# Ten splits of weights made on GpSimd instead of VectorE at the start of a kernel's second half

### What is the reference?

```python
x = x + jnp.tanh(g_xattn[0]) * _L0_xattn_ref(_layernorm(x), ctx_4096, ctx_4096)        # first half
x = x + jnp.tanh(g_ffn[0]) * _L0_ffn_ref(_layernorm(x), ...)                           # first half
x = x + jnp.tanh(g_xattn[1]) * _L1_xattn_ref(ctx_4096, _layernorm(x), ctx_4096)        # second half
x = x + jnp.tanh(g_ffn[1]) * _L1_ffn_ref(_layernorm(x), W1, b1, A1, B1, p_scores)      # second half

def _L1_xattn_ref(k, q, v):            # 16 batches, 128 channels, 1024 positions
    scores = jnp.einsum('bcn,bcm->bnm', k, q) / jnp.sqrt(jnp.float32(k.shape[1]))
    return jnp.einsum('bnm,bcm->bcn', jax.nn.softmax(scores, axis=-1), v)

def _L1_ffn_ref(x, W, b, A, B, p_scores):
    z = jnp.einsum('bsd,od->bso', x, W) + b
    u = jnp.einsum('bsd,edr->ebsr', x, A)
    m = jnp.einsum('ebsr,ero,e->bso', u, B, p_scores)
    gamma = jnp.minimum(0.5 * norm(z) / (norm(m) + 1e-6), 1.0)
    return z + gamma * m
```

### What does the change do?

The ten subtractions that make the low parts leave DVE's list and join POOL's. DVE had one at the end of each of the ten tiles; POOL has one at the end of its turn, behind the normalisation of the next tile and whatever else that turn holds. The loads, ACT's high parts and the waits for the semaphores stay.

```diff
@@ gpsimd
+            def split(n):
+                pool.wait_ge(stage_hi, n + 1)
+                nc.gpsimd.tensor_tensor(SPLITS[n][2], staged(n), SPLITS[n][1].bitcast(FP),
+                                        ALU.subtract).then_inc(stage_lo, 1)
...
                     if n == 4 and more:
                         q_low(b + 1, 1 - s)
+                    if fixed(b, 2) and splits_in(b, n):
+                        split(splits_in(b, n)[0])
                 if more:
                     normalise(b + 1, 0)
+                if fixed(b, 2) and splits_in(b, TILES - 1):
+                    split(splits_in(b, TILES - 1)[0])
@@ vector
-            def split(n):
-                dve.wait_ge(stage_hi, n + 1)
-                nc.vector.tensor_tensor(SPLITS[n][2], staged(n), SPLITS[n][1].bitcast(FP),
-                                        ALU.subtract).then_inc(stage_lo, 1)
...
-                    if fixed(b, 2) and splits_in(b, n):
-                        split(splits_in(b, n)[0])
```

### Where does the old version spend its time?

How to read it: one execution, slowest core, us unless ns; L and a number is a source line. 1 busy time by engine, 2 the same in 40 slices (tenths; PEclk the granted TensorE clock), 3 DMA queues, 4 the chain that set the end, 5 groups by cost and what they waited for, 6 DMA issues and landing times.

```text
span 1337.3 us, 23580 instructions
## 1 busy us (share of the span) xinstructions
PE 1235.7 (92%) x7408; PEld 1108.7 (83%) x7408; DVE 963.4 (72%) x2275; ACT 728.0 (54%) x1449; POOL 598.1 (45%) x583
## 2 busy tenths in 40 slices
PE   3589999999999998569999999999999999999976
PEld 2468888888888887458999999999899999999965
DVE  3788888888888885378577667766876686678641
ACT  5755566656655531256565555565655565556431
POOL 2565555556565543244345334534453444345310
PEclk9799999999999999789999999999999999999997
DMA  6422333432322311332011111110111011101000
GB/s 226 126 71 87 98 96 111 126 89 86 86 86 86 100 43 48 128 111 91 28 41 64 32 36 58 47 47 31 63 47 47 31 63 47 47 31 64 1 17 31
DMA packets 42683, 92.64 MB, mean 69 GB/s; under 512 B 4752, under 2 KB 22288, under 8 KB 42640
## 3 DMA queue, kind: packets, MB, share of 16 engines
q1 hardware_dynamic: 42640, 92.11, 21.8%
HBM read 62.67 MB, written 16.78 MB: 59 GB/s over the span
## 4 chain that ended last, share of the span: by engine, by line
PE 41%; DVE 10%; issue 4%; ACT 2%; POOL 0%; DVEq 0%; DMA 0%; POOLq 0%; ACTq 0%
PE ps_t L1561 6%; PE ps_f L84 6%; PE ps_f L86 6%; PE ps_f L85 6%; PE ps_o L84 3%; PE ps_o L86 3%; PE ps_o L85 3%; DVE neg_row_max L1382 3%; PE ps_s L84 3%; PE ps_s L85 3%; PE ps_s L86 3%; DVE probs_t_lo L1396 2%; DVE bn L1348 1%; DVE x L1404 1%; DVE y_t_lo L1409 1%
## 5 line engine op out<-in xcount | busy, mean ns | idle before, releaser
L1155 POOL TENSOR_SCALAR probs<-probs,row_inv,tanh_gates 128x1024 f32<-128x1024 f32 x128 | 153.7, 1201 | 228.9 <-DVE row_inv L1389 223.8
L1243 ACT ACTIVATE probs_t_hi<-ps_t 128x512 fp32r<-128x512 f32 x256 | 138.6, 595 | 119.1 <-PE ps_t L1561 119.0
L1382 DVE TENSOR_REDUCE neg_row_max<-ps_s 128x1 f32<-128x1024 f32 x128 | 155.6, 1216 | 61.6 <-PE ps_s L86 61.3
L1234 ACT ACTIVATE probs<-ps_s,neg_row_max 128x1024 f32<-128x1024 f32 x128 | 143.3, 1120 | 58.8 <-DVE neg_row_max L1382 58.8
L1396 DVE TENSOR_TENSOR probs_t_lo<-ps_t,probs_t_hi 128x512 fp32r<-128x512 f32 x256 | 163.9, 682 | 9.8 <-ACT probs_t_hi L1243 9.7
L84 PE MATMUL ps_o<-probs_t_hi,v_t_lo 128*128 128x256 f32 x512 | 152.7, 298 | 4.0 <-DVE x L1404 4.0
L1561 PEld LDWEIGHTS ps_t<-ident,probs 128*128 128x128 f32 x1024 | 116.8, 140 | 44.3 <-POOL probs L1155 16.8
L1561 PE MATMUL ps_t<-ident,probs 128*128 128x128 f32 x1024 | 138.1, 276 | 15.3 <-DVE probs_t_lo L1396 8.3
L86 PE MATMUL ps_o<-probs_t_hi,v_t_hi 128*128 128x256 f32 x512 | 145.5, 284 | 0.0
L85 PE MATMUL ps_o<-probs_t_lo,v_t_hi 128*128 128x256 f32 x512 | 145.4, 284 | 0.0
L84 PE MATMUL ps_f<-a_w_hi,y_t_lo 128*128 128x384 f32 x384 | 134.4, 350 | 3.8 <-ACT ps_f L1277 1.7
(11 more groups left out here) (213 smaller groups left out, 3277.6 us busy)
## 6 DMA issues: line engine op xcount, KB each, us to landing
x_ln<-in_x SPq DMA_DIRECT2D x16, 512.0 KB, 3.5
ctx<-in_ctx SPq DMA_DIRECT2D x16, 512.0 KB, 5.2
x_res<-in_x SPq DMA_DIRECT2D x16, 512.0 KB, 6.2
x_dram<-x SPq DMA_DIRECT2D x16, 512.0 KB, 5.3
x2in<-x_dram SPq DMA_DIRECT2D x16, 512.0 KB, 3.2
ctx_stage<-in_ctx SPq DMA_DIRECT2D x16, 512.0 KB, 4.1
ctx_stage<-in_ctx_t SPq DMA_DIRECT2D x16, 512.0 KB, 3.7
out<-z SPq DMA_DIRECT2D x16, 512.0 KB, 2.7
```

The source lines that it names most:

```text
L1155: nc.gpsimd.tensor_scalar(pr[n % 2][:, :], pr[n % 2][:, :], rinv[:, n:n + 1], tg[:, 0:1], ALU.mult, ALU.mult).then_inc(prob_r, 1)
L1234: nc.scalar.activation(pr[n % 2][:, :], ps_s[n % 2][:, :], ACT.Exp, bias=nmx[:, n:n + 1], accum_out=rsum[:, n:n + 1]).then_inc(exp_r, 1)
L1243: nc.scalar.activation(pth[g % 2][:, 4 * h:4 * h + 4, (n % GT) * P:(n % GT + 1) * P], ps_t[h][:, :].rearrange("p (k t) -> p k t", t=P), AC ...
L1382: nc.vector.tensor_reduce(nmx[:, n:n + 1], ps_s[n % 2][:, :], AX.X, ALU.max, negate=True).then_inc(max_r, 1)
```

### How long did it take before?

| what | value |
|---|---|
| median of 3 runs (lowest to highest) | 1338.82 us (1338.69 to 1342.55) |
| the profiled execution: time, span | 1339.07 us, 1337.3 us |
| busy over the span: PE, DVE, ACT, POOL | 92%, 72%, 54%, 45% |
| transposes of a tile over the span (L1561, PE) | 138.1 us for 128 tiles |
| row maximum (L1382, DVE), mean | 1216 ns |
| low part of half a tile (L1396, DVE), mean | 682 ns |
| the ten splits on DVE (L1457), first and last start | 569.0 us, 620.9 us |
| row maxima that open the first and close the last of the ten tiles with a split, starts | 564.49 us, 622.08 us |

### Faster or slower?

The kernel needs nearly the same time, 0.46% less.

The changed kernel takes 1333.4 us (median of 7 runs, 1331.76 to 1335.19) against 1339.42 us (7 runs, 1337.0 to 1342.55) before: a ratio of 0.9954 with a 95% interval of 0.9944 to 0.9965, or 6.0 us less. The span of its profiled execution is 1331.5 us, against 1337.3 us.

The account below looks back on a forecast made before the run. It took the ring over DVE and ACT, not PE, to bound the ten tiles; gains of 1.2 us in four, 0.6 in four and nothing in two, about 7 us in all, gave 1332 us, between 1327 and 1338.

Parts of the forecast that it names:

- a ring: Plain tile before: row maximum, exponentials, high part on ACT, low part on DVE, next row maximum; 5.0 us with handovers.
- The mechanism: Low part leaves the DVE and ACT ring, so DVE goes on to the next row maximum while ACT still copies.
- PE is not the limit where the change acts: Waits from 550 to 650 us: 9.1% for low parts on DVE, 6.8% for high parts on ACT, not PE.
- POOL's low part costs 2.38 us: The subtraction on POOL takes 2.38 us, read from the context's low part of the same shape.
- On POOL the low part makes a new ring of 3.9 us a plain tile: Low part ahead of the normalisation of the tile after: about 7.8 us over two tiles, 3.9 a tile.
- The ten tiles gain about 7 us: Of 57.6 us: four plain tiles gain about 1.2 each, four with values' low part 0.6 each, two heavy ones nothing.
- The gain reaches the end whole: Everything behind the ten tiles follows PE at its own pace, so the about 7 us should arrive whole.
- The way to the other side: POOL's 2.38 us delays a normalisation, PE idles, clock stays at 0.59 longer: near 1344 us; chance of slower 0.09.

### Why was the prediction right?

The main cause of the gain is that the change broke a ring. In the kernel before DVE kept its order: the low part of a weight waited for ACT's high part, and the next row maximum stood behind it, so that row maximum, exponentials, high part and low part followed one another and a plain tile took 5.0 us. With the ten low parts left on DVE and only put behind the next row maximum, the kernel took 1329.74 us against 1340.24 us, DVE as busy as before (963.2 us against 963.4 us), a plain tile at 3.7 us. So neither POOL nor a lighter DVE is needed for the gain, and the change reached 6.0 us where this reached 10.5 us. In the profiled pair the change gained 5.8 us: 4.3 us in the opening of the second half (from its first row maximum to that of tile 7 of batch 1), where the ring was, and 2.3 us in the end of the kernel, which isn't shown to be the change's; the stretch between them lost 1.0 us, and the second half began 0.3 us earlier.

The mechanism was forecast right. That the time came out within 2 us of the forecast is in part luck, as the sum shows.

- *PE is not the limit where the change acts.* Right. With extra matmuls that held the clock at 1.00 in the kernel before, its plain tiles still took 4.6 to 5.0 us and its opening 76.9 us against 77.2 us.
- *POOL's low part costs 2.38 us.* It took 2.38 us, against 1.23 us for an undisturbed one on DVE. The Trainium skill, GPSIMD Engine Reference, section 4.1, says that an elementwise operation with two inputs is about 2 times slower there; the trace agrees with 1.9.
- *On POOL the low part makes a new ring of 3.9 us a plain tile.* Two tiles measured 3.69 and 3.84 us, a good size; POOL's four plain turns, from the start of one normalisation to the next, took 5.53, 3.53, 4.00 and 3.71 us. What bounds the short ones is PE's own work as well: with the subtractions cut to one column a tile took 3.70 us with PE busy throughout.
- *The ten tiles gain about 7 us: 1.2 us in each of four plain ones, 0.6 us in each of four that also make a low part of the values, nothing in the two that also make the low part of the context or of q.* This sum was too high. Between the row maxima that open the first and close the last of the ten tiles, the time went from 57.6 us to 49.8 us, but the row maximum is DVE's mark, and DVE had run ahead. PE waits for POOL's normalisations, and by their starts the ten turns went from 57.6 us to 53.2 us, 4.3 us less. POOL's timeline has the normalisations that open the first turn and the one behind the last, first in the kernel before, then in the changed one:

```profile
564.76 1.19 POOL L1155 TENSOR_SCALAR probs<-probs,row_inv,tanh_gates 128x1024 f32<-128x1024 f32 x1 [0.24 <-DVE row_inv L1389]
...
622.34 1.19 POOL L1155 TENSOR_SCALAR probs<-probs,row_inv,tanh_gates 128x1024 f32<-128x1024 f32 x1 [1.36 <-DVE row_inv L1389]
```

```profile
564.92 1.19 POOL L1160 TENSOR_SCALAR probs<-probs,row_inv,tanh_gates 128x1024 f32<-128x1024 f32 x1 [0.24 <-DVE row_inv L1398]
...
618.16 1.19 POOL L1160 TENSOR_SCALAR probs<-probs,row_inv,tanh_gates 128x1024 f32<-128x1024 f32 x1
```

The turns by kind, all in us:

| turns of POOL | before | changed | gain | gain forecast | low parts cut to one column |
|---|---|---|---|---|---|
| four plain | 20.96 | 16.77 | 4.2 | 4.8 | 16.19 |
| four with a low part of the values | 22.19 | 21.20 | 1.0 | 2.4 | 16.46 |
| two with the low part of the context or of q | 14.43 | 15.27 | -0.8 | 0 | 10.97 |

The terms that were mis-sized are those of the turns in which POOL has other work. The forecast set POOL's busy time, about 7 us, against the 6.9 us of the tile with the context's low part, and left out that POOL waits in that turn: 2.0 us for ACT's high part of the context, behind which the new low part stands with all of its 2.34 us. This turn went from 7.39 to 8.80 us. The kernel before, then the changed one:

```profile
581.93 1.20 POOL L1155 TENSOR_SCALAR probs<-probs,row_inv,tanh_gates 128x1024 f32<-128x1024 f32 x1 [4.64 <-DVE row_inv L1389]
...
589.32 1.19 POOL L1155 TENSOR_SCALAR probs<-probs,row_inv,tanh_gates 128x1024 f32<-128x1024 f32 x1
```

```profile
582.08 1.20 POOL L1160 TENSOR_SCALAR probs<-probs,row_inv,tanh_gates 128x1024 f32<-128x1024 f32 x1 [1.93 <-DVE row_inv L1398]
585.29 2.39 POOL L1144 TENSOR_TENSOR c_lo<-ctx_stage,c_hi 128x1024 fp32r<-128x1024 f32 x1 [2.02 <-ACT c_hi L1227]
...
588.56 2.34 POOL L1154 TENSOR_TENSOR a_w_lo<-z,a_w_hi 128x1024 fp32r<-128x1024 f32 x1
590.88 1.63 POOL L1160 TENSOR_SCALAR probs<-probs,row_inv,tanh_gates 128x1024 f32<-128x1024 f32 x1
```

- *The gain reaches the end whole.* Nearly. At the starts of PE's transposes in tiles 0 to 4 of batch 1 the changed kernel was 3.5 to 4.6 us ahead, at the end of the opening 4.6 us, and the middle, from the row maximum of tile 7 of batch 1 to the last one, took back 1.0 us. DVE's larger lead was lost at once: by the row maximum that closes the ten tiles it was 7.6 us (622.08 against 614.47 us), by the next one 4.4 us (626.60 against 622.24 us). The last low part on POOL, of A1, stood before a normalisation and the reciprocal root for the FFN's layernorm, and DVE, which had run ahead, waited for that. DVE's timeline in the changed kernel:

```profile
615.95 1.29 DVE L1405 TENSOR_TENSOR probs_t_lo<-ps_t,probs_t_hi 128x512 fp32r<-128x512 f32 x2 [0.26 <-ACT probs_t_hi L1252]
620.24 0.81 DVE L1384 TENSOR_SCALAR ln_out<-x,mean_var_x,rstd_x 128x1024 f32<-128x1024 f32 x1 [2.99 <-POOL rstd_x L1169]
```

- *From the opening to the end.* Of the opening's 4.3 us, the middle took back 1.0 us, and the end, from the last row maximum on, added 2.3 us; with the 0.3 us by which the second half began earlier this is the 5.8 us of the profiled pair. So the forecast of 1332 us came close with two errors against each other: the 7 us were 4.3 us, and 2.3 us came from an end that nobody had reckoned with. The end is not shown to be the change's: the kernel before with extra matmuls in batch 0 alone also had the shorter end, 63.1 us against 65.3 us, at the same clock of 0.74 in its last piece as the changed kernel.
- *The way to the other side: PE waits for a normalisation behind POOL's low part, and its clock falls.* It happened, twice: PE waited 3.56 and 5.34 us, and the clock was 0.68 and 0.74 in those tiles. It did not turn the result. The clock's part was small: with extra matmuls that held it at 1.00 in those tiles the opening was 1.0 us shorter, and the median of 1334.2 us was no lower. The larger cost is POOL's time itself: cut to one column per subtraction, with part of the FFN's product left out, the kernel took 1325.9 us, 14.3 us less than the kernel before where the change took 6.0 us less.

### What carries over to other kernels?

When an engine that keeps its order waits each turn for another engine's copy, look at where the wait stands in its list before moving the work to a free engine. Putting it one step later, behind what the next engine is waiting for, kept all the work on the faster engine and gained 10.5 us where the move gained 6.0 us (8.3 and 4.3 us in the opening alone, where both act). When work goes to an engine that looks idle, look at what it waits for in that turn: idle time that lies ahead of the new work takes up none of it. Measure a gain at the engine that sets the pace later on (here PE's transposes), not at one that can run ahead of it and wait.

### What did the runs show of the hardware beyond that?

**A shorter list on DVE had a pause in the issue.** All three kernels whose DVE list lacks the ten low parts need 635.8 to 635.9 us for the middle, from the row maximum of tile 7 of batch 1 to the last one; all three that have them need 634.8 us. In the changed kernel DVE paused in batch 2, ahead of the first layernorm of the FFN in the loop, with no wait that the profile shows:

```profile
663.73 1.28 DVE L1405 TENSOR_TENSOR probs_t_lo<-ps_t,probs_t_hi 128x512 fp32r<-128x512 f32 x2
665.40 0.81 DVE L1384 TENSOR_SCALAR ln_out<-x,mean_var_x,rstd_x 128x1024 f32<-128x1024 f32 x1 [0.39 <-issue]
```

In the kernel before, the same two, without it:

```profile
668.09 1.28 DVE L1396 TENSOR_TENSOR probs_t_lo<-ps_t,probs_t_hi 128x512 fp32r<-128x512 f32 x2
669.41 0.81 DVE L1375 TENSOR_SCALAR ln_out<-x,mean_var_x,rstd_x 128x1024 f32<-128x1024 f32 x1
```

The changed kernel's lead over the kernel before fell by 0.34 us there, and by about 0.1 us at the same place of each of the five later passes of the loop. What causes it was not tried.

**POOL and DVE disturbed each other.** A layernorm on DVE that took 0.80 us in the kernel before took 2.82 us beside POOL's low part, and the normalisation on POOL that began before the layernorm had ended took 1.63 us in place of 1.20 us. The changed kernel's timeline of both engines (the normalisation stands above):

```profile
588.56 2.34 POOL L1154 TENSOR_TENSOR a_w_lo<-z,a_w_hi 128x1024 fp32r<-128x1024 f32 x1
...
588.63 2.82 DVE L1372 TENSOR_SCALAR ln_out<-x2in,mean_var_x,rstd_x 128x1024 f32<-128x1024 f32 x1 [0.67 <-POOL rstd_x L1133]
```

In the kernel before, the low part on DVE took 2.59 us beside POOL's low part of the context, and 1.23 us alone; and its layernorm:

```profile
579.26 1.23 DVE L1457 TENSOR_TENSOR a_w_lo<-m,a_w_hi 128x1024 fp32r<-128x1024 f32 x1 [1.02 <-ACT a_w_hi L1293]
...
585.15 2.40 POOL L1144 TENSOR_TENSOR c_lo<-ctx_stage,c_hi 128x1024 fp32r<-128x1024 f32 x1 [2.03 <-ACT c_hi L1218]
...
586.05 2.59 DVE L1457 TENSOR_TENSOR a_w_lo<-z,a_w_hi 128x1024 fp32r<-128x1024 f32 x1 [1.33 <-ACT a_w_hi L1293]
...
590.95 0.80 DVE L1363 TENSOR_SCALAR ln_out<-x2in,mean_var_x,rstd_x 128x1024 f32<-128x1024 f32 x1
```

The Trainium skill, SBUF — State Buffer, section "Who interferes with whom", says that an operation on DVE with two inputs in SBUF contends with a POOL operation that reads SBUF, and that one in a 2-port mode, which a `tensor_scalar` can enter, contends with POOL. These rows agree, though none shows in which mode the layernorm ran.

**The end of the kernel hangs on PE's clock.** PE works there in short pieces between waits, and the last piece ran at a mean granted clock of 0.68 in the kernel before (37.30 us, PE busy 22.63) and 0.74 in the changed one (35.02 us, PE busy 20.42) with the same instructions. Five of six profiled kernels had an end of 63.0 to 63.7 us, from the last row maximum on, the kernel before 65.3 us. One execution of each kernel was profiled, so it isn't shown that the longer end belongs to this kernel. What decides which of the two levels of clock PE gets there stays open.
